# The first weight column block of the gate/up stage moved into the activation-quantising loop, in an 8-core Trainium2 transformer layer

### What does this kernel compute?

```python
def _weight_quant(w):
    scale = 1.0 / clip(mean(abs(w)), 1e-05)
    return clip(round(w * scale), -1, 1) / scale
def _act_quant(x):
    scale = 127.0 / clip(max(abs(x), axis=-1, keepdims=True), 1e-05)
    return clip(round(x * scale), -128, 127) / scale
def _bitlinear(x, w):
    return einsum('bsi,oi->bso', _act_quant(x), _weight_quant(w))
def ffn(x, w_gate, w_up, w_down):           # hidden 1024, inner 4096
    gate = silu(_bitlinear(x, w_gate))
    up = _bitlinear(x, w_up)
    return _bitlinear(gate * up, w_down)
x = x + layernorm(attn(layernorm(x)))       # x1
x = x + layernorm(ffn(layernorm(x)))
```

### What was edited?

The body of the CG loop becomes a function `cg_tile`. Block 0 is no longer a loop of its own: `cg_tile(0, t)` is called at the end of iteration t of C0. The weight units go through a queue: four (both halves of gate and up of block 0) are emitted in iteration 0 of C0, ahead of its `cg_tile`; the two down units, the loads of block 1 and the six units of block 1 follow over the other iterations. The CG loop then goes over blocks 1 to 7, with the same body and the same units for the block behind.

```diff
--- before.py
+++ after.py
@@ -906,6 +906,57 @@
             UNITS = [("g", 0), ("g", 1), ("u", 0), ("u", 1), ("d", 0), ("d", 1)]
             unit_ts = [1 + i * max(1, (NT - 2) // 6) for i in range(6)]
 
+            silu_done = [0, 0]
+            prod_done = [0, 0]
+            prod_st = [0, 0]
+
+            def cg_tile(ic, t):
+                icpar = ic % 2
+                tpar = t % 2
+                if t == 0:
+                    P.wait("tensor", vv, quv["g"][icpar])
+                    P.wait("tensor", vv, quv["u"][icpar])
+                if ic == 0:
+                    P.wait("tensor", vv, xq3_done[t])
+                P.wait("tensor", ss, silu_done[tpar])
+                P.wait("tensor", vv, prod_done[tpar])
+                for kc in range(8):
+                    P.op("tensor", lambda E, kc=kc, t=t, icpar=icpar, tpar=tpar: E.matmul(
+                        ps_g[tpar][:], xq3_fm[:, kc, t * 128:(t + 1) * 128],
+                        wgq_sb[:, icpar, kc, :], start=(kc == 0), stop=(kc == 7)))
+                for kc in range(8):
+                    mmu = P.op("tensor", lambda E, kc=kc, t=t, icpar=icpar, tpar=tpar: E.matmul(
+                        ps_u[tpar][:], xq3_fm[:, kc, t * 128:(t + 1) * 128],
+                        wuq_sb[:, icpar, kc, :], start=(kc == 0), stop=(kc == 7)), tt)
+                gu_used[icpar] = mmu
+                P.wait("scalar", tt, mmu)
+                P.wait("scalar", vv, prod_done[tpar])
+                silu_done[tpar] = P.op("scalar", lambda E, t=t, tpar=tpar: E.activation(
+                    g_act[:, tpar, :], ps_g[tpar][:], AF.Silu, scale=rsg[:, t:t + 1]), ss)
+                P.wait("vector", ss, silu_done[tpar])
+                P.wait("vector", sc_ps[tpar], prod_st[tpar])
+                prod_done[tpar] = P.op("vector", lambda E, tpar=tpar: E.tensor_tensor(
+                    prod_sb[:, tpar, :], g_act[:, tpar, :], ps_u[tpar][:], OP.mult), vv)
+                P.wait("sync", vv, prod_done[tpar])
+                prod_st[tpar] = P.op("sync", lambda E, ic=ic, t=t, tpar=tpar: E.dma_start(
+                    out=AP(gu_dram.tensor, t * 128 * INNER + ic * 512, [[INNER, 128], [1, 512]]),
+                    in_=prod_sb[:, tpar, :]), sc_ps[tpar], 16)
+
+            c0_queue = ([("unit", m, 0, h) for (m, h) in UNITS]
+                        + [("dma", 1, 0, 0)]
+                        + [("unit", m, 1, h) for (m, h) in UNITS])
+            c0_q = [0]
+
+            def c0_drain(t):
+                want = min(len(c0_queue), 4 + t * (len(c0_queue) - 4) // max(1, NT - 1))
+                while c0_q[0] < want:
+                    kind, a1, a2, a3 = c0_queue[c0_q[0]]
+                    if kind == "dma":
+                        emit_wdma(a1)
+                    else:
+                        emit_qunit(a1, a2, a3)
+                    c0_q[0] += 1
+
             x1t_used = [0, 0]
             x1t_used_s = [0, 0]
             xq3_done = [0] * NT
@@ -1025,46 +1076,14 @@
                     c0_transp(t, i32f)
                     if t + 2 < NT:
                         c0_dma_x1(t + 2)
-                    for ui, (mat, hf) in enumerate(UNITS):
-                        if unit_ts[ui] == t + 1 or (t == NT - 1 and unit_ts[ui] > NT - 1):
-                            emit_qunit(mat, 0, hf)
-
-            silu_done = [0, 0]
-            prod_done = [0, 0]
-            prod_st = [0, 0]
-            for ic in range(8):
-                icpar = ic % 2
+                    c0_drain(t)
+                    cg_tile(0, t)
+
+            for ic in range(1, 8):
                 if ic + 1 < 8:
                     emit_wdma(ic + 1)
-                P.wait("tensor", vv, quv["g"][icpar])
-                P.wait("tensor", vv, quv["u"][icpar])
                 for t in range(NT):
-                    tpar = t % 2
-                    if ic == 0:
-                        P.wait("tensor", vv, xq3_done[t])
-                    P.wait("tensor", ss, silu_done[tpar])
-                    P.wait("tensor", vv, prod_done[tpar])
-                    for kc in range(8):
-                        P.op("tensor", lambda E, kc=kc, t=t, icpar=icpar, tpar=tpar: E.matmul(
-                            ps_g[tpar][:], xq3_fm[:, kc, t * 128:(t + 1) * 128],
-                            wgq_sb[:, icpar, kc, :], start=(kc == 0), stop=(kc == 7)))
-                    for kc in range(8):
-                        mmu = P.op("tensor", lambda E, kc=kc, t=t, icpar=icpar, tpar=tpar: E.matmul(
-                            ps_u[tpar][:], xq3_fm[:, kc, t * 128:(t + 1) * 128],
-                            wuq_sb[:, icpar, kc, :], start=(kc == 0), stop=(kc == 7)), tt)
-                    gu_used[icpar] = mmu
-                    P.wait("scalar", tt, mmu)
-                    P.wait("scalar", vv, prod_done[tpar])
-                    silu_done[tpar] = P.op("scalar", lambda E, t=t, tpar=tpar: E.activation(
-                        g_act[:, tpar, :], ps_g[tpar][:], AF.Silu, scale=rsg[:, t:t + 1]), ss)
-                    P.wait("vector", ss, silu_done[tpar])
-                    P.wait("vector", sc_ps[tpar], prod_st[tpar])
-                    prod_done[tpar] = P.op("vector", lambda E, tpar=tpar: E.tensor_tensor(
-                        prod_sb[:, tpar, :], g_act[:, tpar, :], ps_u[tpar][:], OP.mult), vv)
-                    P.wait("sync", vv, prod_done[tpar])
-                    prod_st[tpar] = P.op("sync", lambda E, ic=ic, t=t, tpar=tpar: E.dma_start(
-                        out=AP(gu_dram.tensor, t * 128 * INNER + ic * 512, [[INNER, 128], [1, 512]]),
-                        in_=prod_sb[:, tpar, :]), sc_ps[tpar], 16)
+                    cg_tile(ic, t)
                     if ic + 1 < 8:
                         for ui, (mat, hf) in enumerate(UNITS):
                             if unit_ts[ui] == t + 1 or (t == NT - 1 and unit_ts[ui] > NT - 1):
```

### Where does the old version spend its time?

The page is one execution under the profiler, slowest core; times in us unless marked ns, Lnnn a source line. Parts: engine busy times, 40 slices in busy tenths (PEclk is TensorE's granted clock), DMA queues, the critical chain, the costliest instruction groups (busy, mean ns, idle before and its releaser), DMA issues.

```text
span 2794.4 us, 28271 instructions; the slowest of 8 cores (2767.9 to 2794.4 us)
## 1 busy us (share of the span) xinstructions
PE 1743.1 (62%) x8592; PEld 681.1 (24%) x8702; DVE 1433.2 (51%) x2025; ACT 1132.9 (41%) x1427; POOL 75.4 (3%) x89
## 2 busy tenths in 40 slices
PE   2889577777787777422221000899889925665566
PEld 0333122222222222111110000344334412332233
DVE  5102466666666666454544555445554335555552
ACT  0330355555555555222222343333333226555543
POOL 0010000000000000000000000001010000000000
PEclk9999777777777777666555555999999967787778
DMA  4240332232232321211113221445454232232220
GB/s 130 27 44 14 80 86 70 70 78 78 73 83 62 78 70 46 61 45 46 45 45 106 68 76 38 145 160 174 151 171 161 87 128 76 98 128 90 91 106 31
DMA packets 83097, 238.46 MB, mean 85 GB/s; under 512 B 23427, under 2 KB 23555, under 8 KB 80902
## 3 DMA queue, kind: packets, MB, share of 16 engines
q1 hardware_dynamic: 48550, 167.88, 17.6%
q0 software_dynamic: 34400, 68.75, 10.3%
HBM read 204.70 MB, written 50.33 MB: 91 GB/s over the span
## 4 chain that ended last, share of the span: by engine, by line
PE 37%; DVE 25%; ACT 20%; issue 10%; DMA 6%; DVEq 1%; another core or an unknown queue 0%; ACTq 0%; SPq 0%; POOLq 0%
PE ps_ws L399 7%; PE ps_g L1048 6%; PE ps_st L510 6%; PE ps_u L1052 5%; PE ps_qk L292 4%; ACT p_raw L517 4%; PE ps_o L545 3%; DVE p_sb L528 3%; DVE d_bfb L1144 3%; DVE mpt L1124 2%; DMA x_rld<-x 2%; ACT xq_i32b L1139 2%; ACT d_bfb L1149 2%; PE ps_v L323 2%; ACT o_sb L564 1%
## 5 line engine op out<-in xcount | busy, mean ns | idle before, releaser
L528 DVE TENSOR_TENSOR p_sb<-p_raw,e_sb 128x512 bf16<-128x512 f32 x640 | 403.9, 684 | 292.6 <-ACT p_raw L517 154.3
L517 ACT ACTIVATE p_raw<-ps_st,negmh 128x1024 f32<-128x1024 f32 x320 | 348.4, 1121 | 253.4 <-PE ps_o L545 143.9
L399 PE MATMUL ps_ws<-wabs,onec_f 128*1 128x512 f32 x384 | 276.4, 861 | 50.3 <-DVE wabs L387 47.1
L510 PE MATMUL ps_st<-q_sb,k_sb 64*128 64x512 bf16 x640 | 234.8, 454 | 98.5 <-ACT p_raw L517 92.5
L1048 PE MATMUL ps_g<-wgq_sb,xq_fm 128*128 128x512 bf16 x1003 | 246.7, 387 | 44.3 <-DVE prod_sb L1062 43.0
L1185 PE MATMUL ps_d<-wdq_sb,xqgu_fm 128*128 128x512 bf16 x995 | 250.3, 413 | 18.5 <-ACT rs L1206 10.4
L711 PE MATMUL ps_pj<-wproj_bf,o_fm 128*128 128x512 bf16 x248 | 92.3, 546 | 251.5 <-ACT o_fm L702 245.2
L1052 PE MATMUL ps_u<-wuq_sb,xq_fm 128*128 128x512 bf16 x1004 | 244.6, 384 | 1.1
L1058 ACT ACTIVATE g_act<-ps_g,rsg 128x512 bf16<-128x512 f32 x128 | 87.7, 685 | 293.5 <-PE ps_u L1052 287.8
L1170 PE MATMUL ps_t<-id_bf,xqgu_tm 128*128 128x128 bf16 x512 | 61.1, 278 | 205.0 <-ACT xqgu_fm L1175 164.0
L1062 DVE TENSOR_TENSOR prod_sb<-g_act,ps_u 128x512 f32<-128x512 bf16 x128 | 86.7, 685 | 181.6 <-ACT g_act L1058 178.9
(11 more groups left out here) (145 smaller groups left out, 1878.3 us busy)
## 6 DMA issues: line engine op xcount, KB each, us to landing
gu_scratch<-prod_sb SPq DMA_DIRECT2D x128, 256.0 KB, 2.6
gu_t<-gu_scratch SPq DMA_DIRECT2D x16, 2048.0 KB, 9.7
wchunk<-wgT SPq DMA_DIRECT2D x32, 512.0 KB, 4.3
wchunk<-wuT SPq DMA_DIRECT2D x32, 512.0 KB, 3.9
wchunk<-wdT SPq DMA_DIRECT2D x32, 512.0 KB, 3.7
x1t<-x_scratch SPq DMA_DIRECT2D x32, 512.0 KB, 4.4
wgf<-wgT POOLq DMA_DIRECT2D x16, 1024.0 KB, 8.2
wuf<-wuT POOLq DMA_DIRECT2D x16, 1024.0 KB, 9.3
```

The costliest lines, as they stand in the source:

```text
L399: mm = P.op("tensor", lambda E, f=f, u=u, upar=upar: E.matmul(ps_ws[:], onec_f32[:], wabs[:, upar, f * 512:(f + 1) * 512], start=(u % 32 = ...
L510: hh=hh, hc=hc: E.matmul(ps_st[m2][:, bi * 512:(bi + 1) * 512], k_sb[hh:hh + 64, hc, kc * 128:(kc + 1) * 128], q_sb[hh:hh + 64, hc, qd * 5 ...
L517: st_free[m2] = P.op("scalar", lambda E, m2=m2, m3=m3: E.activation(p_raw[:, m3, :], ps_st[m2][:], AF.Exp, bias=negmh[:], scale=1.0), ss)
L528: m3=m3: E.tensor_tensor(p_sb[:, m3, bi * 512:(bi + 1) * 512], p_raw[:, m3, bi * 512:(bi + 1) * 512], e_sb[:, par, off:off + 512], OP.mult ...
```

### How fast was the old version?

| | |
|---|---|
| time, median of 3 | 2798.45 us (2795.43 to 2804.14) |
| profiled execution's own time / span of its slowest core | 2795.93 / 2794.4 us |
| 1526 to 1751 us (C0): busy of 225 us | PE 16.19, DVE 126.08, ACT 91.76; TensorE clock 0.50 |
| 1751 to 1817 us (CG, first block): busy of 66 us | PE 59.05, DVE 32.13, ACT 22.93; clock 0.95 |
| 1817 to 1888 us (CG, next block and the start of another): busy of 71 us | PE 65.36, DVE 35.81, ACT 26.39; clock 0.98 |
| 2255 to 2794 us (end of CG, CD): busy of 539 us | PE 308.96, DVE 276.90, ACT 272.85; clock 0.75 |

### What did the forecast say?

C0 bound by a serial VectorE-ScalarE chain, the block behind by TensorE. Iteration 0 to 1575, fourteen iterations 307 us, the last 16: block 1 81 us later, set to 84, giving 2882 us, range 2857 to 2910.

### Did it help?

Slower: a run takes 3.6% more time than it did.

The changed kernel takes 2892.9 us (median of ten; 2889.67 to 2911.02) against 2793.07 us for the kernel before in the same runs: a ratio of 1.0362, 95% interval 1.0339 to 1.0385, so slower by 99.8 us between the medians.

The account below looks back on a forecast made before the run.

Parts of the forecast that it names:

- order in the streams: In C0, tile t's product stands on VectorE ahead of the next iteration, so its whole path is inserted; slower, chance 0.95.
- the rivals: Set for the experiments, no chance given: the work costs that much beside C0 in any order, or the unit queue is main cause.
- The weight units hide under the insertion: In C0's iterations, the weight units were to hide under the inserted path of matmuls, Silu and product.
- A table load in front of Silu and another in front of Ln: On ScalarE in C0: a 1.28 us load behind the wait for the matmuls, then another 1.28 for the next iteration's Ln.
- The insertion per iteration: In C0: 7.66 us from copies to product's end plus 1.28 for Ln's table; iterations go from 12.99 to 21.9 us.
- colder matmuls: In C0, matmuls starting colder than the first tile of the kernel before, at clock 0.50, could add 10 to 25 us.
- a warm clock or a hidden load: In C0, a warm clock or a hidden table load would take off as much as colder matmuls add, 10 to 25 us.
- Fourteen iterations: In C0, fourteen iterations of 21.9 us each were to give 307 us.
- Iteration 0: In C0: three more units, 27 us, with ScalarE waiting some 8 us per second-half load; end near 1575 instead of 1540.
- The sum: Block 1 starts at about 1898, 81 us later than at 1816.77; set to 84 for the whole change.
- the last one: C0's last iteration, to the end of its matmuls, was to take 16 us.

### Why was the prediction right, and which terms were off?

**The main cause, as said: order in the streams.** The forecast was that the matmuls of block 0 would not run beside C0, the loop that quantises the activations, but be inserted in its chain, since the product of tile t stands on VectorE ahead of the first instruction of the next iteration and waits, through Silu, for that tile's matmuls. So it was: VectorE waited 98.0 us for Silu in iterations 1 to 14 of C0, where it had not waited for it at all, and the stretch from C0's first LayerNorm to block 1 grew from 296.1 to 399.0 us, by 102.9. With Silu and product placed one iteration later and the load of x1 kept ahead of the store, and with the same work otherwise, the stretch is 295.3 us and the whole kernel 2786.1 us, not to be told from the kernel before (ratio 0.9981, 0.9946 to 1.0017). That is the whole loss, recovered by order alone. It also settles the rivals: the weight units, 27 of the 29 table loads and a TensorE clock of 0.67 in the mean (0.57 with the change) were still there in that run, so none of them makes the loss without the order. One thing the forecast left out: Silu also stands ahead of the next iteration's Ln on ScalarE, which waited 124.0 us for the up matmuls in the same iterations. The run moved Silu and product together, so whether moving the product alone would have done is not shown.

**"The weight units hide under the insertion": right from iteration 1 on.** The units (each quantises half a block of one weight) were forecast to cost nothing beside the inserted path. Iterations with and without a unit both take between 23.0 and 24.0 us. Where they don't hide is iteration 0, which took 48.4 us in place of 19.1. With the new queue alone, and block 0 behind C0 as before, the kernel is 0.4% slower than before (1.0043, 1.0011 to 1.0075).

**"A table load in front of Silu and another in front of Ln": right, 29 of them, 1.283 us each.** With Identity in place of Silu in block 0 alone, which leaves out that block's activation and needs no other table, the kernel took 2848.5 us, 44 less than with the change; the loads are 37.2 us of that. The Trainium skill's page "ScalarE: Activation LUTs", section "What ACT_TABLE_LOAD costs", gives about 1283 ns for a load, which the trace bears out; it adds a drain of about 1380 ns to each switch, which the trace does not show here: from the end of the matmuls at 1635.98 us to the start of Silu at 1637.40 there are 1.42 us, the load and 0.14. Nor does it show where ScalarE is busy up to the load: with Silu one iteration later, the instruction ahead of it ended at 1637.01 us and Silu started at 1638.32, 1.31 us later.

**The insertion per iteration was sized too small: 8.94 us forecast, about 10.8 measured.** The forecast took 7.66 us from the first tile of the kernel before as the path from the last copy to the product's end, and added 1.28 for Ln's table load; in C0 after the change the path is 9.43 (1629.52 to 1638.95). Two things were wrong with that tile. It belongs to row tile 0, whose copies had been done long before, so its matmuls started at 1751.16, ahead of the end of the last copies at 1751.47; in C0 they start 0.36 us behind them. That is 0.67 us. And it was taken as the cold case, but its sixteen matmuls took 5.1 us, those in C0 6.1: another 1.0. The forecast named colder matmuls as a risk of 10 to 25 us, set a warm clock or a hidden load against it, and put 3 us in the sum. Fourteen iterations came to 333 us in place of 307, 26 us more.

**Iteration 0 was sized too large: 27 us for three further units, about 21 measured.** The last unit ended 40.4 us after the first LayerNorm statistics, in place of 19.2. ScalarE waited 6.84 and 6.71 us for the second halves, not 8, and the rest of the three units came to some 7.7 us, where the forecast left 11. The iteration ended at 1568 rather than 1575.

**The sum.** Forecast: block 1 later by 81 us, set to 84. Measured in the stretch: 102.9, as the fourteen iterations were 26 us too short in the sum, the last one 1 (17.4 in place of 16), and iteration 0 some 6 too long. The whole kernel lost a little less, 99.8 us between the medians. That the forecast of 2882 us came as near as 11 us to the 2892.9 measured is in part luck: the change was sized 16 us too small, but the sum started from 2798.45 us, 5 more than the 2793.07 of the kernel before in the runs of the result. The cold clock is worth 39.6 us of the stretch against a full clock, by the run in which 72 added matmuls behind each tile kept TensorE at a granted clock of 1.00; the forecast priced it through the first tile, which ran partly cold itself (5.1 us, where a tile at full clock takes 3.6).

**Why the overlap wins nothing even when it works.** With Silu and product one iteration later (2786.1 us) block 0's 65.6 us as a stage are gone, and as much is paid elsewhere: iteration 0 is longer by 23.0 us (42.1 against 19.1), iterations 1 to 14 by 35.3 (236.4 against 201.2; in them Ln's table load, the product and two more units stand in the chain), and the last, up to block 1, by 6.6. Those are 64.9 us against 65.6.

### What carries over to other kernels?

Moving work into a loop whose engines have idle time is no overlap as long as its last instruction stands in the busiest chain's stream ahead of the next iteration: read the program order of each engine, and place the consumers of the moved work, here Silu and the product, an iteration later. When doing so, look at the DMA queue's stream as well, since a load put behind a store that waits for that consumer is late by the same path: with the load behind the store VectorE waited 38.2 us for it and the kernel took 2818.5 us, with the load ahead of the store 2786.1. A duration taken from another place as the price of the moved path must be from an instance that waits for what the moved one will wait for, and that runs at the same granted clock.

### What did the runs show of the hardware?

Filling TensorE's idle time kept its granted clock up. With 56 added matmuls behind each tile, idle time of 3.5 us ahead of the transposes was followed by a tile of 6.4 us; with 72, where TensorE was idle for no more than 1.4 us at a time, every tile from iteration 1 on took 3.6 us at a granted clock of 1.00, the level of 2.4 GHz. The length of the idle time alone does not tell how cold a tile is: with Silu and product one iteration later, the tile behind 7.5 us of idle time took 6.5 us and the one behind 11.1 us took 4.9. Start to start, the sixteen warm matmuls took 3.45 us, 215.6 ns each, and eight cold ones 3.37 us, 421 ns each. The Trainium skill's page "TensorE: Matmul & The Clock Gate", section "Wait — 56ns, not 53.3ns?", gives 215.7 ns warm and 426.7 ns cold for 512 columns; the trace agrees on the warm figure and is 1% below the cold one.
